# New step orders and lags in a pipelined retention stage, and its preparing DMAs moved from the sync queue to ScalarE

## The chip, the cores and the metric

One core of a Trainium2 chip runs the whole program. The metric is device time in microseconds; three executions of the kernel before took 1132.65, 1136.31 and 1139.08, median 1136.31. The profile is of the one that took 1139.08. TensorE (PE) does matrix products and transposes, VectorE (DVE), ScalarE (ACT) and GpSimd (POOL) work on rows and tiles, and SyncE (SP) issues DMAs. Each engine executes its own instructions in order; they meet through semaphores.

## The reference

Two transformer-like layers over 32 sequences of 256 tokens with 128 features. The change lies in the first block of the first layer, retention with 8 heads of 16 features, and in what prepares the next block:

```python
q, k, v = (layernorm(x) @ W for W in (Wq, Wk, Wv))      # in 8 heads
# per chunk, with a decay per head:
attn = (q_c @ k_c.T) * D                                # D: causal decay
o = attn @ v_c + (q_c * decay_q) @ S
S = decay_s * S + (k_c * decay_k).T @ v_c
x = x + o_all_heads @ Wo
h2 = layernorm(x)                                       # input of the experts
logits = h2 @ w_router.T                                # which expert a token goes to
```

The blocks behind it (16 experts with one chosen for each token, attention with 16 heads, and a block for a chosen eighth of the tokens) are computed by code that the change does not touch.

## The kernel before

`retention_phase` handles a sequence of 256 tokens (two tiles of 128) as one item. A head's 256 tokens are treated as two chunks of 128, with one state between. For an item the steps are: statistics of x and their moments (VectorE, `stats1_of`, `moments1`), the inverse deviation (GpSimd, `inv_std1`), the normalised h (ScalarE, `norm1`), its transposes (TensorE, `transpose_h`, into half of the bank `ps_turns`), their copy `copy_hT`, the projections `project_qk` and `project_kv`, the copies `copy_qk` and `copy_v`, the score products (`scores`, L475, one bank for each of four head tiles), four decay products (`decay_scores`, `D_[0]` to `D_[3]`, L323, each over 512 elements in 128 partitions), the state (`decayed_k`, `sum_state`, `mask_state`), the value products (`sum_values`, L486 for the state's part and L492 for the scores' part), `copy_oT`, the output product and its `residual`, then the same normalisation a second time (`stats2_of`, `moments2`, `inv_std2`, `norm2`), `transpose_h2`, `copy_h2T`, the router product `route` and `copy_logits`. GpSimd also keeps h2 and its transposes (`keep_h2`, `keep_h2T`) and scales the late queries (`decay_q`). Most buffers between the steps exist twice. Scores, q and k, k and v, h and o transposes, and everything behind the output have one set of PSUM banks each; the tail's bank `ps_tail` is used in turn for output, transposes and logits.

Each engine has a list of (step, lag), handed to `pipeline`. In turn `it` an engine runs its listed steps in that order, each for sequence `it - lag`. The first 8 turns and the last ones are written out, the 24 between are a loop of 12 rounds with two turns. Nothing reorders instructions: the list is the order. `after(engine, semaphore, count)` puts a wait ahead of the next instruction. `sum_values` waits for all four decay products of its sequence (`score_done`), for the late queries and for the state. `scores` waits for the products of the sequence before, as they read the same banks.

SP loads x in four parts with the tables between, then waits for a zeroed tile, writes it ten times into `sorted_in` (528 KB each), loads the experts' first weights (`expert_up`, 4096 KB), and waits until these have landed. In the last four sequences VectorE also does one step each of the expert choice (`choose_early`).

## Time and profile before

| | us |
|---|---|
| median of three executions | 1136.31 |
| profiled execution | 1139.08 |
| its span, first to last instruction | 1137.3 |
| TensorE busy in the span | 993.1 (87%) |
| VectorE busy | 717.7 (63%) |
| GpSimd busy | 704.5 (62%) |
| ScalarE busy | 636.0 (56%) |
| first score product | 12.65 |
| 32nd score products | 195.01 |
| last logits copy of the stage | 212.22 |

The span is 1.8 us shorter than the time of the execution. In the timeline a row is a run of neighbouring instructions of one line; its first number is the start, its second how long the run lasts, and a bracket gives idle time of the engine just before and what ended it. "issue" is time for which the profile shows no releaser. Runs of matrix products overlap with their followers, as the array is pipelined, so distances between starts tell more than lengths. The retention stage is the first 212 us, some 7.5 of the page's 40 slices.

### The profile page before, as it was taken

The page shows a single profiled execution, that of the slowest core. Times are in us where ns is not written, and L with a number is a line of the kernel's source. Part 1 is how long each engine was busy: PE and PEld are TensorE (multiplying, and loading weights), DVE is VectorE, ACT ScalarE, POOL GpSimd, SP SyncE. Part 2 cuts the span into 40 slices and gives each one's busy share as a digit, 9 for nine tenths or more (in the row PEclk, how much of TensorE's full clock was granted, in tenths as well). Part 3 has the DMA queues.
Part 4 walks back from the last instruction along what each step waited for, and adds up shares of the span by engine and source line. Part 5 has one row for each costly group of instructions (what it writes and reads, how often), then busy time and mean ns, then how long its engine had stood idle before and what let it go on. Part 6 is the DMA issues. An engine that isn't in the chain of part 4 may idle for free. (4 is left out here: it accounts for less than half of the span.)

```text
span 1137.3 us, 31484 instructions
## 1 busy us (share of the span) xinstructions
PE 993.1 (87%) x9857; PEld 723.8 (64%) x9858; DVE 717.7 (63%) x1516; ACT 636.0 (56%) x1302; POOL 704.5 (62%) x1530
## 2 busy tenths in 40 slices
PE   7999999578879999638999999999999999945775
PEld 5888888367766666415666666666666666524554
DVE  5777777554334444216678887777877787726753
ACT  4667666211114433222788888878887887741532
POOL 4666666265544555564678888888888888443003
PEclk9999999788999999955999999999999999986969
DMA  8500000311112332164344444444444434211000
GB/s 321 224 0 0 0 0 1 101 43 36 40 52 76 84 83 78 40 192 117 105 123 125 127 123 117 122 131 129 115 127 126 124 117 121 85 30 57 3 2 19
DMA packets 84096, 99.99 MB, mean 88 GB/s; under 512 B 10591, under 2 KB 68159, under 8 KB 83647
## 3 DMA queue, kind: packets, MB, share of 16 engines
q1 hardware_dynamic: 78782, 87.97, 26.1%
q0 software_dynamic: 5248, 11.15, 3.0%
q8 instruction: 41, 0.67, 0.3%
q14 instruction: 25, 0.20, 0.1%
HBM read 61.78 MB, written 36.47 MB: 86 GB/s over the span
## 5 line engine op out<-in xcount | busy, mean ns | idle before, releaser
L1303 DVE TENSOR_REDUCE a_neg_max<-a_slot 128x4 f32<-128x1024 f32 x256 | 301.6, 1220 | 89.2 <-PE a_slot L1444 85.9
L1390 ACT ACTIVATE a_pT<-a_slot 128x1024 f32<-128x1024 f32 x256 | 255.6, 1026 | 16.0 <-PE a_slot L1460 14.5
L1460 PE MATMUL a_slot<-a_q_stack,a_k_stack 75*128 75x256 bf16 x1024 | 156.7, 276 | 3.9 <-issue 1.7
L1444 PE MATMUL a_slot<-a_k_stack,a_q_stack 72*128 72x256 bf16 x1024 | 149.7, 281 | 8.3 <-DMA a_k_stack<-part_dram 6.2
L1475 PE MATMUL a_ps_o<-a_pT,a_v_pad 128*32 128x256 f32 x2048 | 138.3, 388 | 0.0
L1444 PEld LDWEIGHTS a_slot<-a_k_stack,a_q_stack 72*128 72x128 bf16 x1024 | 93.6, 100 | 50.2 <-issue 22.0
L697 POOL DMA_INDIRECT y_rows<-m_total,m_token x80 | 76.6, 957 | 69.9 <-issue 40.4
L1460 PEld LDWEIGHTS a_slot<-a_q_stack,a_k_stack 75*128 75x128 bf16 x1024 | 91.7, 98 | 34.3 <-DVE a_neg_max L1303 9.9
L690 POOL DMA_INDIRECT sorted_in<-h,m_slot x64 | 62.3, 973 | 56.1 <-DVE h L724 38.9
L875 PE MATMUL m_banks<-h2T,shared_up 128*128 (+1 forms) x256 | 69.1, 418 | 28.1 <-DVE m_hidden L751 16.9
L323 DVE TENSOR_TENSOR r_score<-ps_score,r_decay 128x512 f32<-128x512 f32 x128 | 81.5, 678 | 10.1 <-PE ps_score L475 10.0
L1475 PEld LDWEIGHTS a_ps_o<-a_pT,a_v_pad 128*32 128x32 f32 x2048 | 53.7, 109 | 48.6 <-issue 26.6
L920 PE MATMUL m_banks<-expert_up,m_xeT 128*128 x160 | 75.4, 593 | 0.3 <-ACT m_xeT L835 0.3
L802 DVE TENSOR_TENSOR m_hidden_e<-m_gate_e,m_banks 128x512 f32<-128x512 f32 x40 | 27.5, 688 | 76.3 <-issue 53.0
L827 ACT ACTIVATE m_gate<-m_banks 128x512 f32<-128x512 f32 x32 | 18.9, 597 | 101.0 <-PE m_banks L875 68.9
L875 PEld LDWEIGHTS m_banks<-h2T,shared_up 128*128 128x128 f32 x256 | 50.8, 209 | 37.5 <-issue 30.3
L378 ACT ACTIVATE r_h<-x,r_shift,r_rstd 128x128 f32 (+1 forms) x128 | 56.7, 498 | 9.4 <-POOL r_shift L250 9.4
L751 DVE TENSOR_TENSOR m_hidden<-m_gate,m_banks 128x512 f32<-128x512 f32 x32 | 21.9, 685 | 63.1 <-PE m_banks L886 27.4
L842 ACT ACTIVATE m_gate_e<-m_banks 128x512 f32<-128x512 f32 x40 | 23.9, 598 | 46.3 <-PE m_banks L920 37.5
L1218 POOL TENSOR_TENSOR a_part<-a_qk,a_zeros 128x256 bf16<-128x256 f32 x64 | 39.1, 611 | 16.6 <-ACT a_qk L1376 14.0
L248 POOL TENSOR_TENSOR r_rstd<-r_ve,r_half 128x2 f32<-128x2 f32 x64 | 45.3, 708 | 6.0 <-POOL r_minus_mean L245 1.9
L1748 POOL TENSOR_TENSOR d_rstd<-d_ms,d_half_pow 128x4 f32<-128x4 f32 x4 | 4.2, 1043 | 68.1 <-DVE d_ms L1814 68.1
(291 smaller groups left out, 2203.8 us busy)
## 6 DMA issues: line engine op xcount, KB each, us to landing
a_q_stack<-part_dram SPq DMA_DIRECT2D x64, 288.0 KB
a_k_stack<-part_dram SPq DMA_DIRECT2D x64, 288.0 KB
part_dram<-a_part SPq DMA_DIRECT2D x64, 192.0 KB
sorted_in<-h SPq DMA_DIRECT2D x10, 528.0 KB, 13.8
m_xe<-sorted_in SPq DMA_DIRECT2D x40, 132.0 KB
expert_up<-in_eu_dram SPq DMA_DIRECT2D x1, 4096.0 KB, 24.9
part_dram<-a_part SPq DMA_DIRECT2D x64, 64.0 KB
out_dram<-e_x_plus_h SPq DMA_DIRECT2D x32, 128.0 KB, 1.8
```

Of the source, the lines that this page charges most:

```text
L248: nc.gpsimd.tensor_tensor(rstd[:, p], ve[:], half[:], ALU.pow).then_inc(rstd_done, 1)
L323: nc.vector.tensor_tensor(score[:, p, tile], ps_score[tile][:], own, ALU.mult).then_inc(score_done, 1)
L378: ins = nc.scalar.activation(h[:, p, t], x_sb[:, s * TPS + t, :], ACT.Identity, bias=shift[:, p, t:t + 1], scale=rstd[:, p, t:t + 1])
L690: nc.gpsimd.indirect_dma_start(sorted_in, bass.IndirectOffsetOnAxis(ap=slot[:, t:t + 1], axis=0), h2_all[:, t, :], None).then_inc(scattere ...
L697: nc.gpsimd.indirect_dma_start(y_rows, bass.IndirectOffsetOnAxis(ap=token[:, at:at + 1], axis=0), ye[:, t % RING, j], None).then_inc(store ...
L875: ins = nc.tensor.matmul(bank[2 * which + p][:, f * S:(f + 1) * S], shared_up[:, which, f], h2T_all[:, bass.ds(s * S, S)], start=True, sto ...
L920: ins = nc.tensor.matmul(bank[PAIR * (p % 2) + j], xeT[:, p % 2, j], w_up[:, expert[j]], start=True, stop=True)
L1303: nc.vector.tensor_reduce(neg_max[:, p, half, t, g * UNIT:(g + 1) * UNIT], slots[SLOT_OF["m", j]][:], AX.X, ALU.max, negate=True).then_inc ...
L1390: nc.scalar.activation(pT[:, j % PT_RING], slots[SLOT_OF["e", j]][:], ACT.Exp).then_inc(e_read, 1)
L1444: ins = nc.tensor.matmul(slots[SLOT_OF["m", j]][:, q], q_stack[0:QK_ROWS, p, half, head, t * P:(t + 1) * P], k_stack[0:QK_ROWS, p, half, h ...
L1460: ins = nc.tensor.matmul(slots[SLOT_OF["e", j]][:, q], k_stack[0:EXP_ROWS, p, half, head, t * P:(t + 1) * P], q_stack[0:EXP_ROWS, p, half, ...
L1475: ins = nc.tensor.matmul(ps_o[q * APAD:(q + 1) * APAD, g // 2], v_pad[:, p, t, g * UNIT + q], pT[:, (2 * g + t) % PT_RING, q], start=g % 2 ...
```

## The change

It gives TensorE, VectorE, ScalarE and GpSimd new lists, with other orders and some other lags. `project_qk` and `project_kv` become one step `project`, `copy_qk` and `copy_v` one step `copy_qkv`. `copy_hT` takes its sequence a turn earlier, `transpose_h2` a turn later, and `moments2` and `inv_std2` a turn earlier. Two waits are added for the tail's bank (`output` for `h2T_copied`, `route` for `x1_done`), one is loosened. The ten zero stores and the expert load go from SP to ScalarE (`prepare`), once, in turn 6, without SP's waits.

```diff
             for name, to in keep["tables"].items():
                 sp.dma_start(to[:], w[name]).then_inc(tables_in, 16)
-            sp.wait_ge(zeroed, 5)
-            sorted_rows = keep["sorted_in"].rearrange("(p r) d -> p r d", p=P)
-            for at in range(0, NX, ZERO_TILES):
-                sp.dma_start(sorted_rows[:, at:at + ZERO_TILES], zero_rows).then_inc(prepared, 16)
-            sp.dma_start(keep["expert_up"][:], w["eu"]).then_inc(prepared, 16)
-            sp.wait_ge(prepared, PREPARED)
...
-            pipeline(pool, [(keep_h2, 6), (inv_std2, 5), (decay_q, 3), (inv_std1, 0), (keep_h2T, 5)], B, FIRST)
+            pipeline(pool, [(keep_h2, 6), (decay_q, 3), (inv_std1, 0), (keep_h2T, 6), (inv_std2, 4)], B, FIRST)
...
-            pipeline(dve, [(stats1_of, 0), (settle2, 5), (decayed_k, 3), (moments2, 5), D_[0], D_[1], (settle1, 0), D_[2],
-                           (mask_state, 3), (moments1, 0), D_[3], (residual, 4), (stats2_of, 4), (choose_early, 6)], B, FIRST)
+            pipeline(dve, [D_[0], D_[1], (mask_state, 3), (residual, 4), D_[2], (stats1_of, 0), (settle1, 0), D_[3],
+                           (moments1, 0), (stats2_of, 4), (settle2, 4), (decayed_k, 2), (moments2, 4), (choose_early, 6)], B, FIRST)
...
+            def prepare(s, p, r):
+
+                if isinstance(s, int) and s == FIRST - 2:
+                    nc.scalar.dma_start(keep["expert_up"][:], w["eu"]).then_inc(prepared, 16)
+                    sorted_rows = keep["sorted_in"].rearrange("(p r) d -> p r d", p=P)
+                    for at in range(0, NX, ZERO_TILES):
+                        nc.scalar.dma_start(sorted_rows[:, at:at + ZERO_TILES], zero_rows).then_inc(prepared, 16)
...
-            pipeline(act, [(copy_qk, 3), (copy_v, 3), (copy_hT, 2), (copy_h2T, 6), (norm1, 1), (copy_logits, 6), (copy_oT, 4),
-                           (norm2, 5)], B, FIRST)
+            pipeline(act, [(norm1, 1), (copy_oT, 4), (copy_h2T, 6), (norm2, 5), (copy_hT, 1), (copy_qkv, 2),
+                           (copy_logits, 6), (prepare, 0)], B, FIRST)
+            act.wait_ge(prepared, PREPARED)
...
             def output(s, p, r):
                 after(pe, oT_copied, s + 1)
-                after(pe, logits_kept, s - 1)
+                after(pe, h2T_copied, s - 1)
+                after(pe, logits_kept, s - 2)
...
             def route(s, p, r):
                 after(pe, h2T_copied, s + 1)
+                after_most(pe, x1_done, s + 3, B)
...
-            pipeline(pe, [(scores, 3), (sum_values, 4), (route, 6), (sum_state, 3), (project_qk, 2), (output, 4),
-                          (transpose_h, 1), (project_kv, 2), (transpose_h2, 5)], B, FIRST)
+            pipeline(pe, [(sum_values, 4), (transpose_h2, 6), (scores, 3), (sum_state, 3), (output, 4), (transpose_h, 1),
+                           (project, 2), (route, 6)], B, FIRST)
```

TensorE in the last turn ahead of the loop, before. L475 are the scores, L486 and L492 the values.

```order
L475 MATMUL ps_score<-r_qT,r_kT 128x256 x8
L486 MATMUL ps_turns<-r_q_late,r_state 128x128
L492 MATMUL ps_turns<-r_score,r_v_pad 32x128 x16
L517 MATMUL ps_tail<-r_router,r_h2T 128x16 x2
L466 MATMUL ps_kv<-r_v_pad,r_k_tok 128x128
L451 MATMUL ps_qk<-r_hT,r_wk 128x256
L452 MATMUL ps_qk<-r_hT,r_wq 128x256
L502 MATMUL ps_tail<-r_wo,r_oT 128x128 x2
L445 MATMUL ps_turns<-ident,r_h 128x128 x2
L458 MATMUL ps_kv<-r_wk,r_hT 128x128
L460 MATMUL ps_kv<-r_wv,r_hT 128x128 x2
L511 MATMUL ps_tail<-ident,r_h 128x128 x2
```

The same turn of the changed kernel, whose lines have other numbers: the values are L484 and L490, the scores L473.

```order
L484 MATMUL ps_turns<-r_q_late,r_state 128x128
L490 MATMUL ps_turns<-r_score,r_v_pad 32x128 x16
L510 MATMUL ps_tail<-ident,r_h 128x128 x2
L473 MATMUL ps_score<-r_qT,r_kT 128x256 x8
L464 MATMUL ps_kv<-r_v_pad,r_k_tok 128x128
L501 MATMUL ps_tail<-r_wo,r_oT 128x128 x2
L446 MATMUL ps_turns<-ident,r_h 128x128 x2
L452 MATMUL ps_qk<-r_hT,r_wk 128x256
L453 MATMUL ps_qk<-r_hT,r_wq 128x256
L456 MATMUL ps_kv<-r_wk,r_hT 128x128
L458 MATMUL ps_kv<-r_wv,r_hT 128x128 x2
L517 MATMUL ps_tail<-r_router,r_h2T 128x16 x2
```

Values stood behind the scores of the next sequence and now stand ahead of them; the router product went from the middle to the end.

VectorE in the last turn ahead of the loop, before. L323 are the decay products, L313 the state mask, L329 the residual.

```order
L291 BN_STATS r_stats<-x 128x6 x2
L308 TENSOR_TENSOR r_k_tok<-ps_kv,r_k_decay 128x128
L343 BN_AGGR r_mv<-r_stats 128x2 x2
L323 TENSOR_TENSOR r_score<-ps_score,r_decay 128x512 x3
L313 TENSOR_TENSOR r_state<-ps_kv,r_own_head 128x128
L299 BN_AGGR r_mv<-r_stats 128x2 x2
L323 TENSOR_TENSOR r_score<-ps_score,r_decay 128x512
L329 TENSOR_TENSOR x<-x,ps_tail 128x256
L335 BN_STATS r_stats<-x 128x6 x2
```

The same turn of the changed kernel; there L317 are the decay products, L307 the mask, L323 the residual and L285 the first statistics.

```order
L317 TENSOR_TENSOR r_score<-ps_score,r_decay 128x512 x2
L307 TENSOR_TENSOR r_state<-ps_kv,r_own_head 128x128
L323 TENSOR_TENSOR x<-x,ps_tail 128x256
L317 TENSOR_TENSOR r_score<-ps_score,r_decay 128x512
L285 BN_STATS r_stats<-x 128x6 x2
L317 TENSOR_TENSOR r_score<-ps_score,r_decay 128x512
L293 BN_AGGR r_mv<-r_stats 128x2 x2
L329 BN_STATS r_stats<-x 128x6 x2
L302 TENSOR_TENSOR r_k_tok<-ps_kv,r_k_decay 128x128
L337 BN_AGGR r_mv<-r_stats 128x2 x2
```

The residual and the first statistics now stand between decay products.

ScalarE of the changed kernel, where turn 6 ends and turn 7 begins.

```order
L429 COPY logits<-ps_tail 128x32
L373 DMA expert_up<-in_eu_dram 128x8192
L376 DMA sorted_in<-h 128x1056 x10
L380 ACTIVATE r_h<-x,r_shift,r_rstd 128x128 x2
L414 COPY r_oT<-ps_turns 128x256
```

The eleven DMA rows stood in SP's stream before; here they stand ahead of the next normalisation.

## Rows read from the trace of the kernel before

**Rows 1.** Windows: stretch, its length, busy us (instructions), granted clock, DMA share, GB/s.
```profile
52.40:195.00 142.60, 139.43 (x1774) 116.19 (x1774) 110.24 (x350) 94.15 (x284) 95.43 (x280) 1.00 0.00 0
...
205.00:216.00 11.00, 4.04 (x15) 3.06 (x16) 3.89 (x9) 4.33 (x10) 4.84 (x12) 0.58 0.07 15
...
284.00:312.00 28.00, 22.50 (x136) 20.40 (x135) 10.71 (x25) 4.67 (x8) 16.02 (x18) 1.00 0.12 41
```

**Rows 2.** Timeline of TensorE, one turn and three scores: start, us, engine, line, operation.
```profile
12.65 2.09 PE L475 MATMUL ps_score<-r_qT,r_kT 32*128 32x256 f32 x16
...
100.30 1.15 PE L475 MATMUL ps_score<-r_qT,r_kT 32*128 32x256 f32 x16 [0.31 <-issue]
...
105.77 0.38 PE L511 MATMUL ps_tail<-ident,r_h 128*128 128x128 f32 x2
106.08 1.15 PE L475 MATMUL ps_score<-r_qT,r_kT 32*128 32x256 f32 x16
107.16 0.49 PE L486 MATMUL ps_turns<-r_q_late,r_state 128*128 128x128 f32 x2
107.58 1.08 PE L492 MATMUL ps_turns<-r_score,r_v_pad 128*32 128x128 f32 x32
108.59 0.62 PE L517 MATMUL ps_tail<-r_router,r_h2T 128*128 128x16 f32 x4
...
111.56 0.38 PE L511 MATMUL ps_tail<-ident,r_h 128*128 128x128 f32 x2
112.25 0.50 PE L475 MATMUL ps_score<-r_qT,r_kT 32*128 32x256 f32 x4 [0.30 <-issue]
...
195.01 1.15 PE L475 MATMUL ps_score<-r_qT,r_kT 32*128 32x256 f32 x16
```

**Rows 3.** VectorE: a group of the page, then the timeline of the same turn.
```profile
L323 DVE TENSOR_TENSOR r_score<-ps_score,r_decay 128x512 f32<-128x512 f32 x128 | 81.5, 678 | 10.1 <-PE ps_score L475 10.0
...
107.25 1.89 DVE L323 TENSOR_TENSOR r_score<-ps_score,r_decay 128x512 f32<-128x512 f32 x3 [0.26 <-PE ps_score L475]
109.56 0.29 DVE L313 TENSOR_TENSOR r_state<-ps_kv,r_own_head 128x128 f32<-128x128 f32 x1 [0.43 <-PE ps_kv L466]
...
110.98 0.42 DVE L329 TENSOR_TENSOR x<-x,ps_tail 128x256 f32 x1 [0.40 <-PE ps_tail L502]
111.51 0.49 DVE L335 BATCH_NORM_STATS2 r_stats<-x 128x6 f32 x2
```

**Rows 4.** Timeline of the start, TensorE and then ScalarE.
```profile
7.40 1.22 PE L451 MATMUL ps_qk<-r_hT,r_wk 128*128 128x256 f32 x2 [0.46 <-ACT r_hT L419]
8.42 1.06 PE L452 MATMUL ps_qk<-r_hT,r_wq 128*128 128x256 f32 x2
10.75 0.69 PE L445 MATMUL ps_turns<-ident,r_h 128*128 128x128 f32 x2 [1.27 <-ACT r_h L378]
11.23 0.63 PE L458 MATMUL ps_kv<-r_wk,r_hT 128*128 128x128 f32 x2
...
10.86 0.83 ACT L402 ACTIVATE r_qT<-ps_qk,r_q_scale 128x256 f32<-128x256 f32 x2
```

**Rows 5.** Timeline of SP's queue; then DMA issues (count, KB, us to landing).
```profile
7.36 0.91 SPq L214 DMA_DIRECT2D x<-in_x_dram  x2
...
10.76 1.57 SPq L226 DMA_DIRECT2D sorted_in<-h  x3
...
21.25 1.12 SPq L227 DMA_DIRECT2D expert_up<-in_eu_dram  x1
...
expert_up<-in_eu_dram SPq DMA_DIRECT2D x1, 4096.0 KB, 24.9
x<-in_x_dram SPq DMA_DIRECT2D x1, 3072.0 KB, 13.6
```

**Rows 6.** Timeline of the stage's end, GpSimd and ScalarE.
```profile
206.79 1.03 POOL L243 TENSOR_TENSOR r_ve<-r_mv,r_eps 128x2 f32<-128x2 f32 x1
...
212.22 0.18 ACT L429 COPY logits<-ps_tail 128x32 f32<-128x32 f32 x1 [1.13 <-PE ps_tail L517]
```

7 lines of the change are left out of this document (2 added, 5 removed).

## The prediction, made before the changed kernel had run

> **What bounds the kernel now.** I read the page's slices first, then the stages, then one turn of the retention pipeline engine by engine. In the retention stage TensorE is busy 139.43 of 142.60 us at full granted clock, the others at most 110.24 [rows 1]. All edits lie in this stage; what follows starts at a barrier and keeps its instructions, so only the stage's length counts.
>
> A turn is the distance between two starts of the score products (L475): 100.30 to 106.08 is 5.78, 106.08 to 112.25 is 6.17 [rows 2]. The second has the loop's branch in it, which shows as 0.30 idle before the scores. The mean is 5.98. From the first scores at 12.65 to the 32nd at 195.01 there are 31 distances, 182.4 us [rows 2]. In the 5.78 turn TensorE's steps follow each other without an idle entry, so before is bound by TensorE's own stream plus the branch. VectorE takes the four decay products (L323) and then still waits for state and output [rows 3]: it is not the bound, but nearly as long in one stretch.
>
> **The new orders.** All matmuls stay. Values, which used to follow the scores of the next sequence, now stand ahead of them with the h2 transposes between. Values of sequence n need all four decay products of n. Before, they had those of the turn before, with scores between as cover. Now the order closes a loop: values(n), transposes, scores(n+1), decays(n+1), values(n+1). Nothing may overlap across it. On VectorE the fourth decay product now stands behind the state mask, the residual, and both statistics of a later sequence, with a wait for the latter's own end.
>
> One round of that loop, from rows:
> - TensorE: state product to values 107.58 - 107.16 = 0.42; values to next step 108.59 - 107.58 = 1.01; two transposes up to the scores 106.08 - 105.77 = 0.31 [rows 2]. Sum 1.74.
> - Scores' start to the first decay: 107.25 - 106.08 = 1.17 [rows 2, 3].
> - VectorE: three decays take 1.89, one 0.68, so starts are 0.605 apart and neighbours overlap by 0.08 [rows 3]. Two are 1.21; mask 0.29 and residual 0.42, each less 0.08, 0.21 and 0.34; third decay 0.60; the two statistics 0.49 [rows 3]; wait for their own end 0.11, as the residual's end to the next statistics (110.98 + 0.42 to 111.51) [rows 3]; last decay 0.68. Sum 3.64.
> - VectorE's end to TensorE: the nearest row is residual's end 111.40 to the transposes at 111.56 [rows 2, 3]; part of that 0.16 is the step ahead, so 0.1.
>
> Together 6.65; I take 6.6, as waits partly overlap work here. Bounds: 6.5 (no wait for the statistics' end) to 6.8 (several waits read one after another behind it). The rest of TensorE's turn, 5.78 - 1.74 = 4.04 from scores to the next values, ends before the decays do at 1.17 + 3.64 = 4.81; about 0.8 is idle each turn, and the branch of 0.39 lies inside it. That is the one gain here, and it is in the 6.6 already.
>
> The 31 distances: 27 at 6.6 are 178.2. The first has no residual and no h2 transposes (6.0) but still slow TensorE steps, 6.3; the second no transposes (6.4 with what their going costs in switching); the last two no statistics, 6.05 each. Sum 203.0 against 182.4: **+20.6** (bounds -2.7 and +5.4 from the turn).
>
> **The start.** Before, the q and k projections of sequence 0 run while the second normalised h is made; now they stand behind its transposes, which start at 10.75 [rows 4]. Then 0.48 for the transposes (to 11.23), two projections of 1.02 each (7.40 to 8.42), and the copies: q's two take 0.83 [rows 4], with k's about 1.1: scores at 14.4 to 14.8 instead of 12.65. I take **+2.1** (0.5 to 2.5, the low end if those projections run as fast as the later ones).
>
> **The DMA issues on ScalarE.** SP's ten zero stores and the expert load, with SP's wait for their landing, leave SP. That gains nothing: SP was done at 22.37, and the load landed 24.9 after its issue at 21.25, at 46 of a stage that runs to 212 [rows 5, 6]. Eleven issues now stand in ScalarE's stream once, ahead of the eighth turn, and behind them its normalisations and copies. No row shows an issue on ScalarE. Lower bound: 0.43 each, as its two for x, 0.91 together [rows 5], 4.7. Upper: SP's own time for these eleven, 10.76 to 22.37, 11.6. SP issued the 3072 KB part of x as the second of two that end at 8.27, then eight more to 12.33; the ten stores together took 10.5 (10.76 to 21.25) because they stood behind a transfer that landed 13.6 us after its issue [rows 5]. In the new order the 4096 KB load heads the queue in the same way, so nine are quick (4.3) and the last two wait for it, some 2 us: 6.4. ScalarE is busy 94.15 of 142.60 [rows 1], 3.95 of a turn before and so free 2.4 of a 6.6 one once the delay is absorbed: **+4.0** (2.3 to 9.2; 0 if an issue costs ScalarE nothing). The Trainium skill, "DMA: Bandwidth & Descriptors", section "Issuing engines are not separate DMA queues", says that a DMA issued from another engine runs on the same DMA engines and that only the sequencer's usually small issue time differs. By it this term would be the lower bound and the total 1.7 less; the ten stores in 10.5 us speak against small here, and no run yet shows it for ScalarE.
>
> **The end.** From the last scores at 195.01 to the last logits copy at 212.41 are 17.4 us [rows 2, 6]. There h2's last moments come a turn after its statistics, behind choice steps, and a norm step of two elements takes GpSimd 1.03 beside one of these [rows 6]. Now h2's moments are taken in the turn of the residual and GpSimd's part too. Added from scores(31): decays without statistics to 4.2, values 1.5, copy and output 1.3, residual, statistics and moments 1.3, GpSimd 1.5, normalisation 1.0, transposes, copy, route, copy 2.0: 12.8. I take **-4.0** (-5 to -1).
>
> **Sum.** 20.6 + 2.1 + 4.0 - 4.0 = +22.7. The profiled execution took 1139.08, so 1161.8 by it. It is 2.8 above the median of 1136.31; put on the median, 1159.0. Its own range is 1150 to 1170.
>
> **Rivals.**
> TensorE stays the bound, and the time is not longer. Mechanism: the decays end within the 4.04 us that the other products give them, and the wait for the residual, which before ends just ahead of the branch, is over so early that the branch's 0.39 is hidden too: 12 x 0.39 = 4.7 less, with start, DMA and end +2.1: 1133.7. It decides at 4.04 from the scores' start to the last decay's end; the rows give 4.81, and VectorE would have to lose a whole decay product. Only an unseen overlap could do that. 0.07. If just part holds, within 0.5% of 1136: 0.05.
>
> ScalarE's queue blocks until nearly all has landed. 10 x 528 KB and 4096 KB are 9.4 MB; x's 3072 KB and what stood ahead took 13.6 us [rows 5], and the expert load landed 24.9 us after its issue behind the ten stores. Then ScalarE stands about 20 us instead of 6.4: 1159 + 13.6 = 1172.6. Against it: SP could issue the last load while most of the stores had not landed. 0.07.
>
> The granted clock falls. After the stage's end, with TensorE busy 4.04 of 11, it was 0.58; with 22.50 of 28, 1.00 [rows 1]. The new turn is busy about 5.7 of 6.6, which by these rows keeps the full level. At the lower level the 2.9 us of TensorE in each round double, +90: 1249. The Trainium skill, "TensorE: Matmul & The Clock Gate", Part 1, says that the gate follows how busy TensorE has been; a stream that now stops in every turn is what that rule warns of. The trace agrees at both its ends, which is why I give it only 0.02.
>
> **Chances and range.** Forecast 0.79, the others as given. About 0.5% (5.7 us) is what a measurement can tell from no change: faster 0.07, same 0.05, slower 0.88. The range 1147 to 1171 holds the forecast's bounds and some of its neighbours.
>
> **What would show it.** Score products 6.5 to 6.8 apart, loop turns with a branch and without alike; TensorE idle before the state product (L484), released by the decay product (L317); VectorE idle about 1.8 before its first decay in each turn, instead of several short waits; one turn near the eighth longer by 4; ScalarE's DMA issues of 6 us together; the last logits copy about 13 us behind the last scores; later stages unchanged. I am wrong if turns are 5.8 or less, or if the idle time before L484 ends with something else.

## The result: 1170.5 us, slower by 2.8%, and the profile after

| | before | after |
|---|---|---|
| median, four executions each (us) | 1136.33 | 1170.52 |
| lowest and highest | 1132.65, 1139.08 | 1166.17, 1172.31 |
| ratio of after to before | | 1.0284, 95% interval 1.0256 to 1.0311 |
| profiled execution | 1139.08 | 1169.04 |
| its span | 1137.3 | 1167.3 |

The forecast was 1159.0 in a range of 1147 to 1171, slower with a chance of 0.88. The direction is right. The time lies half a microsecond above the forecast's own 1150 to 1170 and half a microsecond below the end of the range. So the change costs more than its steps said, and the question is which of them were too small.

The stage's places in both traces (us from the span's start; the last row is VectorE's first instruction behind the stage's barrier, the reduction for the expert choice):

| | before | after | moved by |
|---|---|---|---|
| first score products | 12.65 | 14.60 | +1.95 |
| 32nd score products | 195.01 | 235.94 | +40.9 |
| end of the last logits copy | 212.4 | 251.3 | +38.9 |
| first instruction of the next stage | 214.73 | 253.59 | +38.9 |

Behind the barrier the changed program took 913.7 us to its span's end, the one before 922.6. The kernels below, all with the same instructions there, took 910.4 to 920.1, in no relation to their retention stage. The changed kernel lies within that and the profiled execution of before 2.5 above it, so the 8.9 us between them are no gain of the change as far as these runs show. Single executions are compared up to the barrier, and medians for the whole.

First the ordinary turns. Windows over the loop and over one turn (length, busy time of TensorE, its weight loads, VectorE, ScalarE, GpSimd, then TensorE's granted clock, DMA share, GB/s), after:

```profile
62.00:242.00 180.00, 158.41 (x1961) 127.89 (x1959) 118.85 (x393) 103.39 (x309) 104.47 (x309) 1.00 0.02 8
41.45:59.85 18.40, 7.84 (x76) 6.48 (x75) 4.56 (x15) 5.02 (x15) 4.75 (x16) 0.72 0.96 374
```

TensorE was busy 139.43 of 142.60 us [rows 1], 98%, and now is 158.41 of 180.00, 88%, at full clock all the same. The same matmuls stand in a longer stretch with gaps. The waits from 60 to 180 us (who waited for whom: us in total, times, longest) say what ended them:

```profile
DVE r_score L317 <- PE ps_score L473: 39.4, 18, 2.4
...
PE ps_turns L484 <- DVE r_score L317: 13.6, 17, 0.8
```

TensorE waits for VectorE's decay products once a turn (13.6 us in 17 waits, 0.8 each) and VectorE for the scores once a turn (39.4 in 18, 2.2 each): a loop in which one or the other stands. The page's group of the decay products shows the same: 10.1 us of idle time ahead of it before [rows 3], 72.0 now, 68.6 of it for the scores.

```profile
L317 DVE TENSOR_TENSOR r_score<-ps_score,r_decay 128x512 f32<-128x512 f32 x128 | 84.9, 686 | 72.0 <-PE ps_score L473 68.6
```

One turn in the timeline, TensorE, after (start, duration, operation, and in brackets the idle time just before and what ended it):

```profile
121.15 1.15 PE L473 MATMUL ps_score<-r_qT,r_kT 32*128 32x256 f32 x16
...
126.30 0.49 PE L484 MATMUL ps_turns<-r_q_late,r_state 128*128 128x128 f32 x2 [0.84 <-DVE r_score L317]
126.72 1.08 PE L490 MATMUL ps_turns<-r_score,r_v_pad 128*32 128x128 f32 x32
127.73 0.44 PE L510 MATMUL ps_tail<-ident,r_h 128*128 128x128 f32 x2
128.09 1.15 PE L473 MATMUL ps_score<-r_qT,r_kT 32*128 32x256 f32 x16
...
133.02 0.49 PE L484 MATMUL ps_turns<-r_q_late,r_state 128*128 128x128 f32 x2 [0.78 <-DVE r_score L317]
```

VectorE in the same turn:

```profile
122.31 1.29 DVE L317 TENSOR_TENSOR r_score<-ps_score,r_decay 128x512 f32<-128x512 f32 x2 [2.01 <-PE ps_score L473]
123.52 0.28 DVE L307 TENSOR_TENSOR r_state<-ps_kv,r_own_head 128x128 f32<-128x128 f32 x1
123.71 0.41 DVE L323 TENSOR_TENSOR x<-x,ps_tail 128x256 f32 x1
124.04 0.68 DVE L317 TENSOR_TENSOR r_score<-ps_score,r_decay 128x512 f32<-128x512 f32 x1
124.64 0.47 DVE L285 BATCH_NORM_STATS2 r_stats<-x 128x6 f32 x2
125.24 0.69 DVE L317 TENSOR_TENSOR r_score<-ps_score,r_decay 128x512 f32<-128x512 f32 x1
...
132.28 0.69 DVE L317 TENSOR_TENSOR r_score<-ps_score,r_decay 128x512 f32<-128x512 f32 x1
```

The reader sees the loop of the prediction step by step. From the scores (121.15) to the first decay product (122.31) are 1.16. VectorE runs without a gap but the 0.13 behind the statistics (124.64 + 0.47 to 125.24) until 125.93: 3.62. TensorE starts the state product at 126.30, and the scores stand 1.79 behind that. The sum is 6.94. The next turn has 1.26, 3.62 (129.35 to 132.97), 0.05 and 1.80: 6.73. The turns alternate between these two through the whole loop, 6.84 in the mean against 5.98 before.

Then one turn that is unlike the others, from scores at 41.45 to scores at 59.85. ScalarE there (ACTq is its DMA issuing), after:

```profile
38.88 0.89 ACTq L373 DMA_DIRECT2D expert_up<-in_eu_dram  x1
...
39.81 12.16 ACTq L376 DMA_DIRECT2D sorted_in<-h  x10
52.07 0.88 ACT L380 ACTIVATE r_h<-x,r_shift,r_rstd 128x128 f32<-128x128 f32 x2 [12.75 <-issue]
52.85 0.35 ACT L414 COPY r_oT<-ps_turns 128x256 f32<-128x256 f32 x1
```

And TensorE behind it:

```profile
53.57 1.19 PE L501 MATMUL ps_tail<-r_wo,r_oT 128*128 128x128 f32 x4 [10.55 <-ACT r_oT L414]
54.55 0.64 PE L446 MATMUL ps_turns<-ident,r_h 128*128 128x128 f32 x2
54.98 1.06 PE L452 MATMUL ps_qk<-r_hT,r_wk 128*128 128x256 f32 x2
```

The eleven issues hold ScalarE from 38.88 to 51.97, 13.1 us. Behind them stand a normalisation and the copy of oT (L414), for which TensorE then waits 10.55 us. Taken one by one, the load's issue is 0.89, the first eight stores' 0.45 to 0.57 each, the ninth's 6.06 and the tenth's 1.98. After the stop the k projection (L452) takes 1.06 instead of the 0.60 of later turns: the granted clock of this turn was 0.72, and from 48 to 56 us it stood at the lower of its two levels, 0.50. The turn is 18.40 long, 11.7 more than its neighbours.

### The profile page after: what moved, and what is told of

The parts are those of the page before. It is cut to its first block and busy times, and to the rows that moved or that the text cites. A ratio compares the mean times of both kernels' runs of the same rounds, so it can differ in the third digit from the quotient of the medians.

```text
span 1167.3 us, 31540 instructions
## 1 busy us (share of the span) xinstructions
PE 997.2 (85%) x9858; PEld 725.3 (62%) x9858; DVE 712.2 (61%) x1516; ACT 638.5 (55%) x1302; POOL 707.2 (61%) x1530
## 3 DMA queue, kind: packets, MB, share of 16 engines
q1 hardware_dynamic: 77198, 78.37, 23.1%
## 5 line engine op out<-in xcount | busy, mean ns | idle before, releaser
L1390 ACT ACTIVATE a_pT<-a_slot 128x1024 f32<-128x1024 f32 x256 | 255.7, 1026 | 15.4 <-PE a_slot L1460 13.9
L317 DVE TENSOR_TENSOR r_score<-ps_score,r_decay 128x512 f32<-128x512 f32 x128 | 84.9, 686 | 72.0 <-PE ps_score L473 68.6
L237 POOL TENSOR_TENSOR r_ve<-r_mv,r_eps 128x2 f32<-128x2 f32 x64 | 13.3, 208 | 94.5 <-DVE r_mv L293 84.3
L1218 POOL TENSOR_TENSOR a_part<-a_qk,a_zeros 128x256 bf16<-128x256 f32 x64 | 39.2, 613 | 14.1 <-ACT a_qk L1376 11.6
## 6 DMA issues: line engine op xcount, KB each, us to landing
sorted_in<-h ACTq DMA_DIRECT2D x10, 528.0 KB, 17.6
expert_up<-in_eu_dram ACTq DMA_DIRECT2D x1, 4096.0 KB, 14.2
```

The source lines that it names most:

```text
L317: nc.vector.tensor_tensor(score[:, p, tile], ps_score[tile][:], own, ALU.mult).then_inc(score_done, 1)
L1390: nc.scalar.activation(pT[:, j % PT_RING], slots[SLOT_OF["e", j]][:], ACT.Exp).then_inc(e_read, 1)
```

## The experiments

Eleven kernels. The column "moved by" is the start of the next stage against the 214.73 of before (253.59, +38.9, in the changed kernel). It can be checked against the ratio, which compares the kernel with the kernel before on the same chip; 1% is 11.3 us. The kernel before had medians of 1129.35 to 1132.07 there, so the medians of the table aren't compared with the 1136.33 above. In all eleven kernels the stage's move lies inside the ratio's interval. In the changed kernel itself it doesn't: +38.9 would be 1.034, and the ratio is 1.0284 (1.0256 to 1.0311). There the medians grew by 34.2, 4.7 less than the stage did, and no run shows why.

| kernel | turns in the loop | longest turn | next stage | moved by | median us | ratio (interval) |
|---|---|---|---|---|---|---|
| after, DMAs on SyncE | 6.73, 6.95 | 7.02 | 241.01 | +26.3 | 1158.41 | 1.0234 (1.0185 to 1.0282) |
| before, DMAs on ScalarE | 5.79, 6.16 | 17.98 | 228.97 | +14.2 | 1145.80 | 1.0132 (1.0077 to 1.0187) |
| after, statistics in front | 6.12, 6.20 | 19.59 | 236.93 | +22.2 | 1150.03 | 1.0157 (1.0104 to 1.0210) |
| before, values ahead of scores | 6.53, 6.85 | 7.22 | 237.87 | +23.1 | 1156.39 | 1.0219 (1.0171 to 1.0267) |
| after, stores first | 6.73, 6.95 | 17.58 | 252.40 | +37.7 | 1168.43 | 1.0335 (1.0287 to 1.0383) |
| after, DMAs on SyncE and statistics in front | 6.12, 6.20 | 6.36 | 223.64 | +8.9 | 1139.27 | 1.0064 (1.0038 to 1.0090) |
| before, written out | 5.79 | 5.79 | 209.84 | -4.9 | 1125.00 | 0.9951 (0.9930 to 0.9972) |
| before, values ahead, hT early | 6.14, 6.85 | 7.46 | 231.23 | +16.5 | 1146.29 | 1.0140 (1.0104 to 1.0176) |
| after, DMAs spread on ScalarE | 6.73, 6.95 | 6.98 | 240.56 | +25.8 | 1156.11 | 1.0245 (1.0210 to 1.0281) |
| after, DMAs on SyncE, written out | 6.73 | 7.06 | 239.91 | +25.2 | 1155.35 | 1.0212 (1.0173 to 1.0251) |
| new order, scores first, written out | 6.47 | 6.51 | 230.70 | +16.0 | 1144.93 | 1.0158 (1.0122 to 1.0193) |

**The DMAs back on SyncE, all else changed.**

```diff
+            sp.wait_ge(zeroed, 5)
+            ... ten stores, expert load, wait for prepared (as before)
-            def prepare(s, p, r): ...
-                           (copy_logits, 6), (prepare, 0)], B, FIRST)
-            act.wait_ge(prepared, PREPARED)
+                           (copy_logits, 6)], B, FIRST)
```

> The changed kernel with one edit: the eleven preparing DMAs and the waits around them are on SP as before; all new orders stay. Theory: they hold ScalarE's stream for 13.05 us and the long turn (18.40 between the scores at 41.45 and 59.85) becomes one of 6.7 to 6.8, so the time falls by 11.7 from 1170.5 to about 1159 (1156 to 1162). Rival, the value forecast for this step (4 us of delay, the rest being only covered work): about 1166. Rival, the issues are hidden behind the decay ring: 1170.

Measured: no long turn is left, the turns of the loop are as in the changed kernel, and the next stage starts 12.6 us earlier. Of these, 11.6 are the long turn (18.40 against 6.77). The other 1.0 lies in the first turn (7.03 against 6.38) and behind the last scores (15.3 against 14.6), less 0.4 elsewhere. Among all the kernels with this order on TensorE the first turn varies from 6.04 to 7.06, with either engine issuing, and the end of those with these lists unchanged from 14.6 to 15.4, so that part can't be put down to the issues. SyncE takes nearly as long for them but nobody waits for it; its queue, in this kernel:

```profile
11.57 10.08 SPq L226 DMA_DIRECT2D sorted_in<-h  x10
21.69 1.13 SPq L227 DMA_DIRECT2D expert_up<-in_eu_dram  x1
```

**The kernel before with its DMAs on ScalarE.**

```diff
-            sp.wait_ge(zeroed, 5)
-            ... ten stores, expert load, wait for prepared
+            def prepare(s, p, r): ...                 # as in the change
-                           (norm2, 5)], B, FIRST)
+                           (norm2, 5), (prepare, 0)], B, FIRST)
+            act.wait_ge(prepared, PREPARED)
```

> The kernel before with one edit: the eleven preparing DMAs are on ScalarE in turn 6. Theory: ScalarE stands for some 13 us once; it is busy 3.95 of a turn of 5.98 and so makes up 2 of it, which adds about 11 to 1136.3: 1147 (1144 to 1150), and all other turns keep 5.78 and 6.17. Rival, most of the long turn of the changed kernel came of the new orders in combination: 1140 or less.

Measured: +14.2 rather than 11, in one turn of 17.98 and one of 7.81. ScalarE in this kernel:

```profile
32.90 12.45 ACTq L376 DMA_DIRECT2D sorted_in<-h  x9
45.47 0.37 ACT L402 COPY r_kT<-ps_qk 128x256 f32<-128x256 f32 x1 [12.38 <-issue]
```

The issues take 13.3 here, as they did in the changed kernel (13.1), so the stop is the same. That the old order absorbs less of it, as it leaves TensorE no idle time in a turn, fits 14.2 against 12.6 but wasn't tested by itself.

**The statistics ahead of the first decay product, all else changed.**

```diff
-            pipeline(dve, [D_[0], D_[1], (mask_state, 3), (residual, 4), D_[2], (stats1_of, 0), (settle1, 0), D_[3],
-                           (moments1, 0), ...
+            pipeline(dve, [(stats1_of, 0), (settle1, 0), D_[0], D_[1], (mask_state, 3), (residual, 4), D_[2], D_[3],
+                           (moments1, 0), ...
```

> The changed kernel with one edit: on VectorE the first statistics and the wait for them stand ahead of the first decay product, in its idle time, instead of between the third and the fourth. Theory, the ring values - transposes - scores - decays - values sets the turn: it loses the statistics 0.49 and the wait 0.11, so turns fall from 6.84 on average to 6.2, some 27 of them, 17 us in all: 1153 (1150 to 1157). Rival, the norm chain GpSimd - ScalarE at the head of a turn or TensorE's own stream sets it: unchanged, 1170.

Measured: turns of 6.12 and 6.20, the stage 16.7 us shorter. VectorE in this kernel:

```profile
121.97 1.29 DVE L317 TENSOR_TENSOR r_score<-ps_score,r_decay 128x512 f32<-128x512 f32 x2 [1.50 <-PE ps_score L473]
...
123.70 1.28 DVE L317 TENSOR_TENSOR r_score<-ps_score,r_decay 128x512 f32<-128x512 f32 x2
```

The last two decay products now stand together, from 123.70 to 124.98, where they took from 124.04 to 125.93 in the turn above. The statistics and the wait for their end had put 0.60 between the last two (124.64 to 125.24). In front of the first decay, where VectorE waits anyway, they cost nothing, and the turn without the branch fell by 0.61, from 6.73 to 6.12 (the one with it by 0.75). That the turn shrinks by what was taken from VectorE's stretch shows that this stretch lies in the loop. The long turn grew in exchange, from 18.40 to 19.59.

**The values ahead of the scores, as the only edit of the kernel before.**

```diff
-            pipeline(pe, [(scores, 3), (sum_values, 4), (route, 6), (sum_state, 3), (project_qk, 2), (output, 4),
+            pipeline(pe, [(sum_values, 4), (scores, 3), (route, 6), (sum_state, 3), (project_qk, 2), (output, 4),
```

> The kernel before with one edit: TensorE's values stand ahead of the scores, nothing else. The decay ring alone is values 1.63, scores to first decay 1.17, VectorE's four decays with mask and moments 2.9, wake 0.2: 5.9, which TensorE's own 5.78 nearly covers. But the residual stands behind the fourth decay and the h2 transposes at the end of TensorE's turn wait for it: 1.17 + 2.9 + 0.34 behind the scores' start, then transposes and values again, about 6.3 a turn. Theory: turns 6.2 to 6.4, 0.3 more than before, 1146 (1142 to 1151). Rival, only the decay ring counts: 1136 to 1139.

Measured: slower by more than expected, turns of 6.53 and 6.85. The expectation had the residual in the loop; here another wait ends later. TensorE in this kernel, two places of one line:

```profile
104.76 0.46 PE L486 MATMUL ps_turns<-r_q_late,r_state 128*128 128x128 f32 x2 [0.31 <-ACT r_hT L419]
...
111.59 0.48 PE L486 MATMUL ps_turns<-r_q_late,r_state 128*128 128x128 f32 x2 [0.61 <-ACT r_hT L419]
```

The values wait for the copy of hT of the sequence two ahead (it is read from the bank `ps_turns`, into which the values go). In the old list of ScalarE that copy comes only behind `copy_v`, which waits for TensorE's last projection. So the swap alone closes another loop, through ScalarE. The first place shows it: the copy ends at 104.62 and the values start at 104.76. In the second, behind the loop's branch, the copy has ended at 111.15 and the values start at 111.59. There the name in the bracket misleads; the next kernel shows what it is.

**The same, with that copy a turn earlier.**

```diff
-            pipeline(act, [(copy_qk, 3), (copy_v, 3), (copy_hT, 2), (copy_h2T, 6), (norm1, 1), (copy_logits, 6), (copy_oT, 4),
-                           (norm2, 5)], B, FIRST)
+            pipeline(act, [(copy_qk, 3), (copy_v, 3), (copy_h2T, 6), (norm1, 1), (copy_logits, 6), (copy_oT, 4),
+                           (norm2, 5), (copy_hT, 1)], B, FIRST)
```

> The kernel before with the values ahead of the scores on TensorE (the run before this had that alone: turns of 6.53 and 6.85, next stage at 237.9), and with ScalarE's copy of hT moved one turn earlier: issued at the end of the turn that makes it rather than one turn later behind copy_v. Theory (that run was bound by a ring in which the values' copy, copy_v, precedes copy_hT on ScalarE and TensorE's next projection waits for copy_hT): with the copy a turn earlier, the wait of the first transposition product or projection for it goes, the turn is set by the scores, decays and values alone, and falls from 6.69 to about 6.3, the next stage begins near 228 and the time is about 1146 to 1148. Rival (the order of the values and scores alone costs the 0.7 us a turn, through the decays): turns stay 6.6 to 6.7, next stage at 236 to 238, time about 1156.

Measured: the wait for the copy is gone and the stage is 6.6 us shorter, so it was the bound of the turns without the branch, which fell to 6.14. Those with it stay at 6.85, and the next stage starts at 231.2, between the two expectations. VectorE's residual and TensorE in this kernel, the values on either side of the branch:

```profile
100.59 0.41 DVE L329 TENSOR_TENSOR x<-x,ps_tail 128x256 f32 x1
...
101.10 0.41 PE L511 MATMUL ps_tail<-ident,r_h 128*128 128x128 f32 x2
101.43 0.46 PE L486 MATMUL ps_turns<-r_q_late,r_state 128*128 128x128 f32 x2
...
108.23 0.48 PE L486 MATMUL ps_turns<-r_q_late,r_state 128*128 128x128 f32 x2 [0.59 <-issue]
```

In the turn without the branch the residual ends at 101.00 and the transposes of h2 start 0.10 behind it, then the values, then the scores: the loop that the expectation of the run before this had, at 6.14 where 6.2 to 6.4 were told. In the other turn 0.59 us pass ahead of the values for which the profile names no releaser. The trace's entries of TensorE's sequencer name them: the branch with its arithmetic takes it from 107.26 to 107.67, and a row of waits for the values, read one after another, from 107.72 to the weight load at 108.23. Everything that the values wait for was done by 106.82. So it is both, about 0.4 and 0.5 us, partly while the transposes still run. The change's earlier `copy_hT` is thus needed by its new order on TensorE. Whether merging the projections and their copies costs anything isn't shown by this run.

**The zero stores first, the expert load last, on ScalarE.**

```diff
                 if isinstance(s, int) and s == FIRST - 2:
-                    nc.scalar.dma_start(keep["expert_up"][:], w["eu"]).then_inc(prepared, 16)
                     ... ten stores
+                    nc.scalar.dma_start(keep["expert_up"][:], w["eu"]).then_inc(prepared, 16)
```

> The changed kernel with one reordering: on ScalarE the ten zero stores are issued ahead of the expert load, which comes last. Same eleven transfers, same queue, same place in the turn. Theory (the block belongs to what heads the queue: in the changed kernel the first eight stores took 0.45 to 0.57 us each and the ninth 6.06 us while the 4096 KB load was under way ahead of them): with the load last no store waits for it, the issues together take about 6 us rather than 13.1, the long turn falls from 18.4 to about 12, and the time by about 6 us, to some 1164. Rival (ScalarE waits once about nine issues are outstanding, whatever they carry, and goes on as bytes land): the ninth or tenth issue still takes 4 to 8 us, the issues 11 to 13 us in all, the long turn stays within 1.5 us of 18.4 and the time within 2 us of 1170. The next stage's first VectorE operation, at 253.6 in the changed kernel, tells them apart: about 247 by the theory, 252 to 254 by the rival.

Measured: the rival's times (long turn 17.58, next stage 252.40), but not its pattern of one long wait at the ninth or tenth issue. The issues take 12.2 us instead of 13.1 and the next stage starts 1.2 us earlier, 0.8 of it by the long turn and the rest outside it. The median doesn't show so little (1.0335 against 1.0284). ScalarE in this kernel:

```profile
38.91 10.11 ACTq L375 DMA_DIRECT2D sorted_in<-h  x9
49.04 1.25 ACTq L376 DMA_DIRECT2D expert_up<-in_eu_dram  x1
50.39 0.88 ACT L380 ACTIVATE r_h<-x,r_shift,r_rstd 128x128 f32<-128x128 f32 x2 [11.86 <-issue]
```

Taken one by one the issues are 0.77, 0.45 and 0.79, and from the fourth on 1.22 to 1.25 each. A store is 528 KB; in 1.24 us that is 436 GB/s, and from 40 to 50 us the DMA engines moved 410 to 422 GB/s. From the fourth issue on ScalarE issues as fast as the stores go, and no faster. My story that the load at the head of the queue makes the stop fell: it moves the stop to other issues and hardly changes its length.

**Both large costs taken out.**

```diff
# the edits of "DMAs back on SyncE" and of "statistics ahead of the first decay product", together
```

> The changed kernel with both of its larger costs taken out: the eleven transfers issued by SyncE as before the change, and on VectorE the statistics of the next sequence (stats1, settle1) put ahead of the first decay rather than behind the third. Theory (the two costs are independent): the turns of the loop average 6.16 as with the statistics in front alone, no turn is longer than 8, the next stage begins near 253.6 - 12.6 - 16.7 = 224.3, and the time is 1170 - 29 = about 1141, ratio about 1.004 to 1.008 to the kernel before; what is left is the later start of 2 us and a turn of 6.16 rather than 5.98. Rival (the long turn and the long ordinary turns overlap in part, so the costs do not add): the next stage begins at 228 or later and the time is 1145 or more.

Measured: next stage at 223.64 where 224.3 was expected, ratio 1.0064 where 1.004 to 1.008 was. The two costs add. What is left against before, 8.9 us in the stage, is the later start (1.9), 31 distances of 6.16 rather than 5.88 (190.97 less 182.36: 8.6), less an end that is 1.6 shorter. The distances are still the same loop, without the statistics: in the turns of 6.12 the last decay product is done 0.04 us before the values start.

**The DMAs spread over ScalarE's turns.**

```diff
             def prepare(s, p, r):
-                if isinstance(s, int) and s == FIRST - 2:
-                    ... all eleven
+                if isinstance(s, int) and FIRST - 6 <= s < FIRST - 1:
+                    ... two stores
+                if isinstance(s, int) and s == FIRST - 1:
+                    ... the expert load
```

> The changed kernel with its eleven transfers still issued by ScalarE, but spread: at the end of ScalarE's list two zero stores in each of turns 2 to 6 and the expert load in turn 7, where the changed kernel issues all eleven in one turn. Theory (ScalarE is held only when it issues faster than the transfers go: one store of 528 KB took 1.24 us per issue in the run with the stores first, some 420 GB/s, so two stores need 2.5 us of a turn of 6.7): no issue takes over 1.3 us, each pair costs ScalarE 1 to 2.5 us, which its idle time of about 2.4 us a turn covers, no turn is longer than 8, the next stage begins at 241 to 243 as with the transfers on SyncE, and the time is about 1158 to 1160. Rival (whatever ScalarE issues delays TensorE, since the transfers themselves slow the stage or the first issues wait for the loads of x under way): the sum of the early turns is again 8 us or more above that of the run with the transfers on SyncE, and the next stage begins at 249 or later.

Measured: the theory. ScalarE in one of these turns and at the load:

```profile
38.12 0.34 ACTq L374 DMA_DIRECT2D sorted_in<-h  x1
...
38.49 0.45 ACTq L374 DMA_DIRECT2D sorted_in<-h  x1
...
44.85 0.35 ACTq L376 DMA_DIRECT2D expert_up<-in_eu_dram  x1
```

Every issue takes 0.34 to 0.49 and none delays a turn. The next stage starts at 240.56, as early as with SyncE issuing (241.01). The same engine, the same eleven transfers: in a row they make one turn of 18.40, and apart they delay none.

**The changed order without the loop.** DMAs on SyncE, the steady turns written out one behind the other:

```diff
-            pipeline(..., B, FIRST)      # four engines
+            pipeline(..., B, B)          # no turn left for the loop, so it isn't emitted
```

> The changed kernel with its eleven transfers on SyncE and the retention stage's steady part written out without a loop; the order in a turn is the changed one, statistics behind the third decay as there. Theory (of the turn's 6.84, 0.11 on average is the branch: the turn with it takes 6.95 and the other 6.73, and the rest is the ring values, scores, first decay, third decay, statistics, last decay): all turns come to 6.73, the last scores are some 12 x 0.22 = 2.6 us earlier than in the run with the loop, the next stage begins at about 238.4 rather than 241.0, the time is about 1155.5. Rival (6.95 and 6.73 differ by the buffers of even and odd sequences): turns stay two kinds, next stage at 241.

Measured: all turns 6.73, as the theory has it, and they gain 2.4 us over the stage. The first turn came out 0.7 us longer than in the kernel with the loop and the end behind the last scores as much, so that the next stage starts at 239.91, not 238.4. The difference between 6.95 and 6.73 belongs to the branch turn and not to buffers.

**The kernel before without the loop.**

```diff
-            pipeline(..., B, FIRST)      # four engines
+            pipeline(..., B, B)
```

> The kernel before with one change: the retention stage's steady part, which is a loop of two turns with a branch on each engine, is written out with no loop on all four engines. Same instructions of work in the same order. Theory (in the kernel before every second turn is 6.17 and the other 5.79, and the branch with the register arithmetic around it is the difference): all turns come to about 5.79, the next stage begins some 12 x 0.38 = 4.6 us earlier, at about 210 rather than 214.7, and the time is 1136.3 - 4.6 = about 1131.7, ratio 0.996. Rival (the two kinds of turn differ by which buffer they use, not by the branch, or a longer straight program costs its own time in fetching instructions): turns stay 5.79 and 6.17 in turn, or all near 6.0 or above, and the next stage begins within 1 us of 214.7 or later; ratio 0.999 or more.

Measured: all turns 5.79, the next stage at 209.84, the median 1125.0, 0.5% below the kernel before (0.9951, interval 0.9930 to 0.9972). A window of its steady turns:

```profile
52.40:190.00 137.60, 137.60 (x1762) 115.29 (x1758) 109.48 (x347) 93.92 (x284) 95.12 (x280) 1.00 0.01 2
```

TensorE is busy in all of the 137.60 us at full clock. This is the version that beats both: the only idle time that the kernel before had in its steady turns was the branch.

**The new order with the scores in front again.** DMAs on SyncE, statistics in front, written out, and:

```diff
-            pipeline(pe, [(sum_values, 4), (transpose_h2, 6), (scores, 3), (sum_state, 3), (output, 4), (transpose_h, 1),
+            pipeline(pe, [(scores, 3), (sum_values, 4), (transpose_h2, 6), (sum_state, 3), (output, 4), (transpose_h, 1),
```

> The changed order with everything that cost time undone but the rest kept: transfers on SyncE, statistics ahead of the first decay on VectorE, no loop, and on TensorE the scores ahead of the values (and of the transposition of h2), as in the kernel before. Theory (the ring is the values standing between the last decay and the next scores; with the scores first they need only the first tile free, so the ring is shorter than TensorE's own work and TensorE sets the turn as in the kernel before): turns about 5.8, first scores at 14.5, last at about 194.5, next stage near 212.5, time about 1128, above the kernel before written out (209.8, 1125.0) by the later start. Rival (another ring of the new order, the residual and the second statistics in the same turn, binds first): turns of 6.0 to 6.15, next stage at 218 to 223, time 1133 to 1138.

Measured: neither. Turns are 6.47, longer than the 6.12 with the values in front, and neither TensorE's own work nor the residual sets them. One turn in this kernel, TensorE, then ScalarE, then VectorE:

```profile
160.67 1.15 PE L471 MATMUL ps_score<-r_qT,r_kT 32*128 32x256 f32 x16 [0.23 <-issue]
...
164.12 0.68 PE L499 MATMUL ps_tail<-r_wo,r_oT 128*128 128x128 f32 x4 [0.28 <-issue]
...
167.14 1.15 PE L471 MATMUL ps_score<-r_qT,r_kT 32*128 32x256 f32 x16 [0.23 <-issue]
...
163.65 0.37 ACT L424 COPY r_h2T<-ps_tail 128x256 f32<-128x256 f32 x1
...
165.93 0.37 ACT L401 COPY r_kT<-ps_qk 128x256 f32<-128x256 f32 x1 [0.49 <-PE ps_qk L451]
166.20 0.84 ACT L403 ACTIVATE r_qT<-ps_qk,r_q_scale 128x256 f32<-128x256 f32 x2
...
165.18 1.28 DVE L324 TENSOR_TENSOR r_score<-ps_score,r_decay 128x512 f32<-128x512 f32 x2
```

The scores wait for q's copy, L403. It ends at 167.04 and the scores start 0.10 later, while the decay products, behind the residual, ended at 166.46; in all turns from the third to the 31st the copy's semaphore comes 0.06 us ahead of the scores' weight load and the decay products' 0.63. So the loop is: scores (160.67), values, the copies of oT and h2T (to 164.02), the output product (164.12, 3.45 behind the scores, and 0.10 behind h2T's copy), the projections, the copies of k and q (165.93 to 167.04), and the next scores at 6.47. It goes through ScalarE twice. In the changed lists the projections stand as one step behind the output and their copies behind them; in the kernel before the projections of q and k stand ahead of the output. With the values in front the same copies have time to spare: in the changed kernel q's is done 2.4 us ahead of the scores. Which of the merged projection, its place and the added wait of the output for h2T it takes to close this loop wasn't tested.

## Why the prediction was right, and where it was not

**The mechanism of the turn** held, but for the branch. Of the four terms, the products ahead of the scores were 1.79 (1.74 told), scores to the first decay 1.16 and 1.26 (1.17), VectorE's stretch 3.62 (3.64), and VectorE's end to TensorE 0.05 in one turn and 0.37 in the next (0.1). TensorE's idle time ends with L317 and stands ahead of L484, as told; VectorE's before the first decay is 2.0 to 2.4 (1.8 told). In the turns without a branch the last decay product is done 0.04 us before the values' weight load starts, all else that it waits for at least 2.0. Moving the statistics out of the loop shortened the turn by their length; that is the test of it.

**The turn's size** was too small by two choices. I took 6.6 where the terms gave 6.65, "as waits partly overlap work"; none did, and the turn without a branch is 6.73. And I put the branch inside TensorE's idle time, with branch turns like the others. They are 6.95. The trace shows why, in the two places of L484 above: the last decay product ends at 132.97 and TensorE starts 0.05 later, but in the turn with the branch it ends at 125.93 and TensorE starts 0.37 later. The step has five waits whose counts are computed from the loop's register. Behind the branch two of them are still to come after the one for the decay products, each with its own register arithmetic: among the trace's entries of the sequencer the decay wait stands at 125.97, the next at 126.07, and the weight load, with the last, at 126.30. In the turn without the branch the other waits are passed by 131.58, and the weight load itself carries the one for the decay products. The Trainium skill, "Advanced Engine Details and Errata", section "Network/Comms", gives 50 to 100 ns for a sequencer to read a semaphore. Of these two steps the first takes 100 ns and the second 230, both with arithmetic in them, so the first agrees with that figure, the second is more than twice it, and no run here shows a bare reading. Written out, with constants for the counts, all turns are 6.73. The upper bound of 6.8 was meant for such a row of waits, and the mean of 6.84 lies above it; I should have asked which turns have one. The turns beyond the long one came to 209.6 against 203.0: 5.8 from the 27 ordinary ones, 0.7 from the first, 0.2 from the last two.

**The DMA issues on ScalarE** were the largest miss, by a factor of three: +4.0 told with bounds of 2.3 to 9.2, and 12.6 measured (11.7 in the long turn). I reasoned that with the load at the head nine issues would be quick and two would wait 2 us. Nine were quick; the other two took 8.0. This is the term of the sum that failed most. The upper bound, 11.6 of SyncE's time less the slack, was also too low: ScalarE took 13.1, and only 0.5 (by the stage) to 1.4 (by the turn) of the slack of 2.4 was used. SyncE's ten stores in 10.5 us [rows 5] were the row to go by, and the run with the stores first gives the rule that this case supports: once some are under way, further issues in a row go at the pace of the transfers, there about 1.24 us for each 528 KB. The rival of a queue that blocks until nearly all has landed, with a stop of 20, was wrong in size as well: the last issue ended at 51.97, 1.1 us ahead of the expert load's landing (38.88 + 14.2) and with the stores, 17.6 us from issue to landing in the median, mostly under way. The truth, 13.1, lies in the middle between my 6.4 and its 20, so I gave that side too little. The Trainium skill, "DMA: Bandwidth & Descriptors", section "Issuing engines are not separate DMA queues", has the sequencer's issue time as usually small against the DMA itself. The trace agrees for issues that are spread (0.34 to 0.49 us each) and differs for issues in a row: 13.1 us of ScalarE's time, about as long as the 14.2 that the load took to land. The same section says that DMAs of all issuing engines run on the same DMA engines. The trace agrees: the core's DMA engines were 0.96 busy, at 374 GB/s, in the long turn with ScalarE issuing, and 0.96 busy, at 356 GB/s, while SyncE issued the same eleven in 11.2 us.

**The other rivals.** TensorE did not stay the bound: from the scores' start to the last decay product's end are 4.78 (121.15 to 125.93), above the 4.04 from which that rival decides.

**The start** was told as +2.1 and measured as +1.95, on the path that was told: transposes at 10.83, the two projections at 11.31 and 12.16, the copies of k and q from 13.34 to 14.46, scores at 14.60.

**The end** was told as -4.0 and measured as -2.1 (15.3 from the last scores to the last logits copy, not 12.8). TensorE and GpSimd in that stretch, after:

```profile
235.94 1.15 PE L473 MATMUL ps_score<-r_qT,r_kT 32*128 32x256 f32 x16
...
240.72 1.08 PE L490 MATMUL ps_turns<-r_score,r_v_pad 128*32 128x128 f32 x32
...
242.93 1.19 PE L501 MATMUL ps_tail<-r_wo,r_oT 128*128 128x128 f32 x4 [0.51 <-issue]
...
248.89 0.66 PE L510 MATMUL ps_tail<-ident,r_h 128*128 128x128 f32 x2 [0.63 <-ACT logits L429]
250.01 1.03 PE L517 MATMUL ps_tail<-r_router,r_h2T 128*128 128x16 f32 x4 [0.46 <-ACT r_h2T L425]
...
245.60 0.95 POOL L237 TENSOR_TENSOR r_ve<-r_mv,r_eps 128x2 f32<-128x2 f32 x1 [1.91 <-DVE r_mv L337]
```

The chain is the one that was told, and three of its terms were short: copy and output took 2.3 instead of 1.3 (L501 lasts 1.19 where it is 0.61 in the loop), GpSimd 2.2 instead of 1.5 (0.95 for an operation on two elements, which ends with a choice step of VectorE, a TENSOR_TENSOR from 245.44 to 246.50; 0.20 in the loop, and also at 240.94 beside a choice step that is a TENSOR_REDUCE), the tail 2.6 instead of 2.0. The granted clock of this stretch (window from 238 to 253, after) was 0.62:

```profile
238.00:253.00 15.00, 8.27 (x60) 6.21 (x60) 9.13 (x19) 5.16 (x13) 6.94 (x15) 0.62 0.01 2
```

I had taken durations of the full clock for a stretch in which TensorE mostly stands, although [rows 1] has 0.58 for the same stretch of before.

**The clock in the loop** stayed at 1.00, as told, with TensorE idle for 0.8 in each turn. In the one stop of 10.55 it fell to 0.50, and the projections behind it start 0.85 apart instead of 0.43.

**The sum.** In the stage the terms now are +1.95, +27.3 for the turns, +11.7 for the long one, -2.1: +38.9 against the +22.7 told. The misses are 6.7, 7.7 and 1.9 us, less 0.1 at the start, all to one side. The profiled execution missed by less, 7.2 (1169.04 against 1161.8), as in this pair the later stages were 8.9 us shorter; the medians missed by 11.5.

That the time still lies in the range is in part luck. The misses come to 16.2 us in the stage, and the range reached only 12 above the forecast: 1136.3 and 38.9 are 1175.2, outside it. What brought the time back in is the later stages, of which the prediction said that they stay as they are, and they differ by 4.7 us in the medians of this pair for no reason that a run shows.

## What to carry to other kernels

When steps are put in a new order, write the loop down: which product waits for which tile, and every instruction that stands on either engine between the two. What is inside costs each turn its full length, what stands outside costs nothing, and two statistics of 0.61 us in or out were 16.7 us here. Draw it through every engine that copies between two products, and draw it again for each new order: my expectation for the values ahead alone left out ScalarE's copy of hT, and the one for the scores in front its copies of k and q. DMA issues belong on an engine that nobody waits for, or a few to a turn; eleven in a row held ScalarE for 13.1 us, spread over six turns they delayed none. And a loop's branch on an engine without any slack is worth its removal (0.5% here), before any reordering.

## What the runs showed that I had not expected

- On ScalarE the pattern of blocked issues depends on what stands first. With the 4096 KB load ahead, eight stores were issued in 0.45 to 0.57 us each and the ninth took 6.06; with the stores first the fourth already took 1.22 and so did all others. The total hardly differs (13.1 and 12.2). What fills up, and how many transfers or descriptors it holds, no run here settles: neither a count of outstanding transfers (nine or three) nor their bytes (8.3 MB or about 1.6) is the same in the two.
- In a row of waits whose counts come from a register, those behind the one that is released last cost TensorE 0.32 us more. In the changed kernel that is all that the branch costs, as the first decay product comes 0.10 sooner behind the scores in that turn: 6.95 against 6.73. In the kernel before, whose TensorE has no idle time to cover them, branch and waits cost 0.38 in every second turn.
- What one edit costs depends on the other lists: the values ahead of the scores cost 0.71 us a turn in the old lists; in the new ones, with the statistics in front, they save 0.35 (6.12 against the 6.47 with the scores first).
- The releaser in a bracket can be one that was done long before. In the kernel with the values ahead alone, the copy of hT is named for 0.61 us of idle time although it had ended 0.44 before; the row of waits behind the branch took that time.
